# Values of an attention layer, projected token-major instead of transposed

**Profile.** The page is one execution under the profiler, slowest core; times in us unless marked ns, Lnnn a source line. Parts: engine busy times, 40 slices in busy tenths (PEclk is TensorE's granted clock), DMA queues, the critical chain, the costliest instruction groups (busy, mean ns, idle before and its releaser), DMA issues.

```text
span 4062.4 us, 46502 instructions; the slowest of 8 cores (4057.4 to 4062.4 us)
## 1 busy us (share of the span) xinstructions
PE 3102.4 (76%) x13711; PEld 1225.6 (30%) x13923; DVE 1832.3 (45%) x2772; ACT 915.2 (23%) x1089; POOL 267.8 (7%) x351
## 2 busy tenths in 40 slices
PE   2444425555555459999999999999999999999996
PEld 1111101111111114343334343433334344334432
DVE  4333354444444434445554444455544444443344
ACT  1333316666666201110001111100011111001100
POOL 1000000000000010000001000000011000001000
PEclk9755559999999669999999999999999999999995
DMA  1000000000000063323234332232234322224305
GB/s 34 16 17 21 11 0 1 1 1 1 1 1 1 11 62 32 32 32 32 32 32 46 40 41 32 32 32 32 32 37 51 39 32 32 32 32 44 35 1 156
DMA packets 254443, 116.10 MB, mean 29 GB/s; under 512 B 233592, under 2 KB 233592, under 8 KB 254208
## 3 DMA queue, kind: packets, MB, share of 16 engines
q0 software_dynamic: 245248, 87.87, 20.5%
q1 hardware_dynamic: 8960, 25.24, 2.0%
HBM read 191.40 MB, written 8.39 MB: 49 GB/s over the span
## 4 chain that ended last, share of the span: by engine, by line
PE 66%; ACT 14%; DVE 9%; issue 7%; DMA 1%; DVEq 1%; POOL 0%; ACTq 0%; SPq 0%; POOLq 0%
PE p_xu L824 19%; PE p_xg L815 19%; PE p_d L857 18%; ACT pTs L639 12%; PE p_st L628 4%; PE p_t L415 2%; DVE acc L865 1%; PE p_pj L315 1%; DVE gbuf L839 1%; DMA out<-o 1%; PE p_pj L298 1%; DVE v_aug L356 1%; PE p_t L348 1%; DVE o L908 1%; DVE acc L721 1%
## 5 line engine op out<-in xcount | busy, mean ns | idle before, releaser
L857 PE MATMUL p_d<-gbuf,wdbuf 128*128 128x512 bf16 x3449 | 828.8, 378 | 70.6 <-DVE acc L865 39.7
L815 PE MATMUL p_xg<-xnh_fm,wgbuf 128*128 128x512 bf16 x3449 | 836.5, 383 | 28.2 <-DMA wdbuf<-w_down 24.1
L824 PE MATMUL p_xu<-xnh_fm,wubuf 128*128 128x512 bf16 x3450 | 828.0, 380 | 3.7
L834 ACT ACTIVATE sgt<-p_xg 128x512 bf16<-128x512 f32 x440 | 262.7, 597 | 2175.5 <-PE p_xg L815 1597.1
L839 DVE TENSOR_TENSOR gbuf<-sgt,p_xu 128x512 bf16<-128x512 bf16 x440 | 302.6, 688 | 976.1 <-PE p_xu L824 976.1
L865 DVE TENSOR_TENSOR acc<-acc,p_d 128x512 f32<-128x512 f32 x896 | 616.8, 688 | 258.0 <-PE p_d L857 244.2
L639 ACT ACTIVATE pTs<-p_st,bias 128x2048 bf16<-128x2048 f32 x256 | 503.6, 1967 | 338.2 <-PE p_st L628 328.6
L815 PEld LDWEIGHTS p_xg<-xnh_fm,wgbuf 128*128 128x128 bf16 x3520 | 346.4, 99 | 448.1 <-issue 40.6
L824 PEld LDWEIGHTS p_xu<-xnh_fm,wubuf 128*128 128x128 bf16 x3520 | 345.4, 98 | 418.9 <-issue 7.0
L857 PEld LDWEIGHTS p_d<-gbuf,wdbuf 128*128 128x128 bf16 x3520 | 284.9, 96 | 610.0 <-issue 390.6
L628 PE MATMUL p_st<-q_fm,k_fm 64*128 64x512 bf16 x1024 | 162.8, 393 | 312.8 <-ACT pTs L639 312.4
(11 more groups left out here) (202 smaller groups left out, 1152.2 us busy)
## 6 DMA issues: line engine op xcount, KB each, us to landing
wgbuf<-w_gate POOLq DMA_DIRECT2D x88, 256.0 KB, 13.2
wubuf<-w_up POOLq DMA_DIRECT2D x88, 256.0 KB, 14.3
wdbuf<-w_down POOLq DMA_DIRECT2D x88, 256.0 KB, 15.3
x_tm<-x SPq DMA_DIRECT2D x16, 512.0 KB, 3.8
x<-x SPq DMA_DIRECT2D x16, 512.0 KB, 4.6
out<-o SPq DMA_DIRECT2D x16, 512.0 KB, 5.3
wgbuf<-sw_gate POOLq DMA_DIRECT2D x22, 256.0 KB, 10.4
wubuf<-sw_up POOLq DMA_DIRECT2D x22, 256.0 KB, 11.0
```

The source lines that it names most:

```text
L815: emit("tensor", lambda te, buf=buf, loc=loc, c=c, tg=tg: te.matmul(p_xg[:, :], wgbuf[buf][:, loc * 1024 + c * 128: loc * 1024 + c * 128 + ...
L824: emit("tensor", lambda te, buf=buf, loc=loc, c=c, tg=tg: te.matmul(p_xu[:, :], wubuf[buf][:, loc * 1024 + c * 128: loc * 1024 + c * 128 + ...
L834: emit("scalar", lambda s, ss=ss: s.activation(sgt[ss][:], p_xg[:, :], AF.Silu), waits=[("t", t_xg), sgt_free[ss]], incs=[("s", 1)])
L857: first=(li == 0), last=(li == len(grp) - 1): te.matmul(pb[:, :], wdbuf[buf][:, li * 1024 + dc * 128: li * 1024 + dc * 128 + 128], gbuf[bu ...
```

**Starting point.**

| | before |
|---|---|
| device time, median of 3 runs | 4165.16 us |
| lowest and highest run | 4066.76 and 4183.53 us |
| the profiled execution: its time, and the span of its slowest core | 4063.94 us, 4062.4 us |
| TensorE busy with matmuls | 3102.4 us (76%) |
| VectorE busy | 1832.3 us (45%) |
| ScalarE busy | 915.2 us (23%) |

**Reference program.**

```python
def holo_linear(x, basis, phase, amp):          # HARMONICS = 32, DIM = 1024
    resonance = jnp.einsum('bli,hi->blh', x, basis)
    w = amp * jnp.cos(phase)
    return jnp.einsum('blh,oh->blo', resonance, w)
...
q = split_heads(holo_linear(x, basis_q, phase_q, amp_q))   # 16 heads of 64
k = split_heads(holo_linear(x, basis_k, phase_k, amp_k))
v = split_heads(holo_linear(x, basis_v, phase_v, amp_v))
attn = jnp.einsum('bhqd,bhkd->bhqk', q, k) * scale
attn = jax.nn.softmax(attn, axis=-1)
out = jnp.einsum('bhqk,bhkd->bhqd', attn, v)
...
xn = _layernorm(x, axis=-1)
x = x + attention(xn) + experts(xn)     # 8 experts, 2 of them per token, and a shared one
```

**Modification.** The value matmul swaps its operands: 128 tokens of the harmonics are the stationary side and 512 value features the moving one, so the result has tokens on the partitions. One strided eviction per matmul puts eight heads into their 65-column slots; ScalarE and VectorE take them in turn, as for q and k. The staging tile, the transposes and the small copies go. In the tile loop the eviction of the transposed low part moves from ScalarE to VectorE.

```diff
-        for p in "qkv":
+        for p in "qk":
             for c8 in range(NC8):
...
-                    emit("scalar", lambda sc_, vs=vs, pb=p_pj[slot]: sc_.activation(
-                        v_stage[vs][:, :], pb[:, :], AF.Copy),
-                        waits=[("t", t_pr), vstage_free[0]], incs=[("s", 1)])
...
-                    for tt in range(4):
...
-                        emit("tensor", lambda te, vs=vs, tt=tt, ps=ps: te.transpose(
-                            ps[:, 0:128], v_stage[vs][:, tt * 128:(tt + 1) * 128],
-                            ident_bf[:]),
-                            waits=[("s", s_vst)] + t1_free[slot2], incs=[("t", 1)])
...
-                        for half in range(2):
...
-                                 v_.tensor_copy(
-                                     v_aug[:, itok * NHEAD * 65 + h * 65:
-                                           itok * NHEAD * 65 + h * 65 + 64],
-                                     ps[:, half * 64: half * 64 + 64]),
...
+        for tt in range(4):
+            itok = tg * 4 + tt
+            for dhalf in range(2):
+                slot = pjflip[0]
+                pjflip[0] = (pjflip[0] + 1) % 4
+                emit("tensor", lambda te, tt=tt, dhalf=dhalf, pb=p_pj[slot]: te.matmul(
+                    pb[:, :], res_sm["v"][:, tt * 128:(tt + 1) * 128],
+                    wT["v"][:, dhalf * 512:(dhalf + 1) * 512],
+                    start=True, stop=True),
+                    waits=[("s", s_res_all), pj_free[slot]], incs=[("t", 1)])
...
+                vdst = bass.AP(v_aug, itok * NHEAD * 65 + dhalf * 8 * 65,
+                               [[NHEAD * 65 * NT, 128], [65, 8], [1, 64]])
...
+                if slot % 2 == 0:
+                    emit("scalar", lambda sc_, vdst=vdst, psrc=psrc:
+                         sc_.activation(vdst, psrc, AF.Copy),
+                         waits=[("t", t_pr)], incs=[("s", 1)])
...
+                else:
+                    emit("vector", lambda v_, vdst=vdst, psrc=psrc:
+                         v_.tensor_copy(vdst, psrc),
+                         waits=[("t", t_pr)], incs=[("v", 1)])
...
                 else:
-                    emit("scalar", lambda sc_, c=c, ps=ps: sc_.activation(
-                        xnl_t[:, c * 128:(c + 1) * 128], ps[:, 0:128], AF.Copy),
-                        waits=[("t", t_now)], incs=[("s", 1)])
-                t1_free[slot] = [("s", cnt["s"])]
+                    emit("vector", lambda v_, c=c, ps=ps: v_.tensor_copy(
+                        xnl_t[:, c * 128:(c + 1) * 128], ps[:, 0:128]),
+                        waits=[("t", t_now)], incs=[("v", 1)])
+                    t1_free[slot] = [("v", cnt["v"])]
```

More of the change, by code:

```diff
@@ L239, in build_nc @@
     res_sm = {p: sb(f"res_sm_{p}", [HARM, 512], BF16, st1) for p in "qkv"}
-    _vs0 = sb("v_stage0", [128, 512], BF16, st1)
-    v_stage = [_vs0, _vs0]
     x_tm = [sb(f"x_tm{b}", [128, D], F32, st1) for b in range(2)]
@@ L290, in build_nc @@
     rsm_free = {p: ("t", 0) for p in "qkv"}
-    vstage_free = [("t", 0)]
     pjflip = [0]
@@ L320, in emit_proj_tg @@
                 rsm_free[p] = ("t", t_pr)
[L321 to L331, removed]
-                             v_.tensor_copy(
[L333 to L336, removed]
-                else:
-                    vs = 0
-                    emit("scalar", lambda sc_, vs=vs, pb=p_pj[slot]: sc_.activation(
-                        v_stage[vs][:, :], pb[:, :], AF.Copy),
-                        waits=[("t", t_pr), vstage_free[0]], incs=[("s", 1)])
-                    pj_free[slot] = ("s", cnt["s"])
-                    s_vst = cnt["s"]
-                    for tt in range(4):
-                        itok = tg * 4 + tt
-                        slot2 = tt % 2
-                        ps = p_t1[slot2]
-                        emit("tensor", lambda te, vs=vs, tt=tt, ps=ps: te.transpose(
-                            ps[:, 0:128], v_stage[vs][:, tt * 128:(tt + 1) * 128],
-                            ident_bf[:]),
-                            waits=[("s", s_vst)] + t1_free[slot2], incs=[("t", 1)])
-                        t_vt = cnt["t"]
-                        for half in range(2):
-                            h = 2 * c8 + half
-                            emit("vector", lambda v_, itok=itok, h=h, half=half, ps=ps:
-                                 v_.tensor_copy(
-                                     v_aug[:, itok * NHEAD * 65 + h * 65:
-                                           itok * NHEAD * 65 + h * 65 + 64],
-                                     ps[:, half * 64: half * 64 + 64]),
-                                 waits=[("t", t_vt)], incs=[("v", 1)])
-                        t1_free[slot2] = [("v", cnt["v"])]
-                    vstage_free[0] = ("t", cnt["t"])
@@ new lines, in emit_proj_tg @@
+                dst = q_fm if p == "q" else k_fm
+                if slot % 2 == 0:
+                    emit("scalar", lambda sc_, dst=dst, c8=c8, tg=tg, pb=p_pj[slot]:
+                         sc_.activation(
+                             dst[:, c8 * T + tg * 512: c8 * T + tg * 512 + 512],
+                             pb[:, :], AF.Copy),
+                         waits=[("t", t_pr)], incs=[("s", 1)])
+                    pj_free[slot] = ("s", cnt["s"])
+                else:
+                    emit("vector", lambda v_, dst=dst, c8=c8, tg=tg, pb=p_pj[slot]:
+                         v_.tensor_copy(
+                             dst[:, c8 * T + tg * 512: c8 * T + tg * 512 + 512],
+                             pb[:, :]),
+                         waits=[("t", t_pr)], incs=[("v", 1)])
+                    pj_free[slot] = ("v", cnt["v"])
@@ new lines, in emit_proj_tg @@
+        for tt in range(4):
[8 more added lines that the diff above has]
+                    waits=[("s", s_res_all), pj_free[slot]], incs=[("t", 1)])
+                t_pr = cnt["t"]
+                rsm_free["v"] = ("t", t_pr)
+                vdst = bass.AP(v_aug, itok * NHEAD * 65 + dhalf * 8 * 65,
+                               [[NHEAD * 65 * NT, 128], [65, 8], [1, 64]])
+                psrc = (lambda pb=p_pj[slot]: bass.AP(
+                    pb, 0, [[512, 128], [64, 8], [1, 64]]))()
+                if slot % 2 == 0:
+                    emit("scalar", lambda sc_, vdst=vdst, psrc=psrc:
+                         sc_.activation(vdst, psrc, AF.Copy),
+                         waits=[("t", t_pr)], incs=[("s", 1)])
+                    pj_free[slot] = ("s", cnt["s"])
+                else:
+                    emit("vector", lambda v_, vdst=vdst, psrc=psrc:
+                         v_.tensor_copy(vdst, psrc),
+                         waits=[("t", t_pr)], incs=[("v", 1)])
+                    pj_free[slot] = ("v", cnt["v"])
@@ L423, in build_nc @@
                         waits=[("t", t_now)], incs=[("s", 1)])
+                    t1_free[slot] = [("s", cnt["s"])]
                 else:
-                    emit("scalar", lambda sc_, c=c, ps=ps: sc_.activation(
-                        xnl_t[:, c * 128:(c + 1) * 128], ps[:, 0:128], AF.Copy),
-                        waits=[("t", t_now)], incs=[("s", 1)])
-                t1_free[slot] = [("s", cnt["s"])]
+                    emit("vector", lambda v_, c=c, ps=ps: v_.tensor_copy(
+                        xnl_t[:, c * 128:(c + 1) * 128], ps[:, 0:128]),
+                        waits=[("t", t_now)], incs=[("v", 1)])
+                    t1_free[slot] = [("v", cnt["v"])]
         hilo_free[hb] = ("t", cnt["t"])
```

**Outcome.** The edit saved 2.6% of the run time.

| | before | after |
|---|---|---|
| device time, median of all runs | 4118.46 us (10 runs) | 3962.82 us (9 runs) |
| lowest and highest run | 4065.38 and 4329.96 us | 3959.43 and 4138.01 us |
| profiled execution: time, span of its slowest core | 4063.94 us, 4062.4 us | 3964.42 us, 3962.9 us |
| start of the first exponential of the attention, same core | 589.02 us | 486.86 us |
| from there to the end | 3473.4 us | 3476.0 us |

The ratio of the times is 0.974, 95% interval 0.9728 to 0.9752: faster by 2.6%. In some executions the cores of a die are granted less clock in the experts; the ratio leaves those out, and for the experiments, made on two chips where single pairs of cores were also granted less, I compare the first stage on all eight cores and the spans of the undisturbed ones, those without that loss.

A forecast was written before the change was run, and what follows sets the result against it. The prediction took the first stage's serial value relay, with engines working one behind the other, as the cost on the path: 4063.9 - 104 (four groups) - 2 (low part) = 3958 us, range 3943 to 4075.

The forecast's parts named there:

- The stretch: First stage, first value matmul to VectorE's next tile: 30.8 us before, put at 4.6 us after, saving about 26 us per group.
- The query projection: First stage: already has the new form with contiguous writes, 263.47 to 267.46 us, 4.0 us, taken as price for the values.
- All of it was on the path: First stage: nothing of the next tile can pass the value copies in VectorE's program order, so all 104 us count.
- 104 us for four stretches: First stage, value projection: about 26 us saved in each of four groups, 104 us.
- 2 us for the low part: First-stage tile loop: moving 128 low-part evictions from ScalarE (278 ns) to VectorE saves about 2 us in all.
- an estimate of 264 ns for a copy: Low-part eviction on VectorE: 128 columns put between 193 ns for 64 columns and 690 ns for 512.
- A lower clock in the experts: Expert stage, over half of the span, bound by TensorE: less granted clock, a 117 us loss, gives about 4075 us.
- Strided writes: Value evictions into 65-wide head slots: could cost more than contiguous ones, but not enough to eat the saving.
- five times the time: Value evictions: strided writes would have to be five times as slow to eat the saving.
- one relay: First stage, values: eight rounds per group of one ScalarE eviction, four transposes and eight 193 ns copies, all counted as gone.
- VectorE idles longer for TensorE than it works on the copies: First stage, value copies: after each 193 ns copy VectorE was said to wait for TensorE longer than it works.

**Why the prediction was right.**

**The main cause.** The kernel became 2.6% faster (ratio 0.974, 0.9728 to 0.9752) because the values no longer pass VectorE as 256 copies of 64 columns. I take as the end of the first stage the start of VectorE's reduction over the queries, as the mean of the eight cores. With the new token-major matmul, no transposes and no staging, but each result taken by eight 64-column VectorE copies, the first stage ended at 534.7 us, against 548.4 us before: 13.7 us less. With one strided 512-column VectorE eviction in place of the eight it ended at 460.0 us: another 74.7 us less, for nothing but the width of the copies and so their number. With ScalarE taking every second of them, which is the changed kernel, it ended at 446.3 us: another 13.8 us. The three make the 102.1 us. The order matters to the split: with staging and transposes kept, but staged once per group in place of eight times and taken by wide copies, the stage ended at 489.0 us, 59.5 us less than before, and leaving transposes and staging out was then worth 28.9 us (to 460.0 us). The 13.7 us are also net of a loss: the narrow copies got slower when they read the float32 result directly, 226 ns in place of 193 ns, which is 8.4 us over 256 copies.

**The stretch was sized right.** I read the price of the value projection as the time from a group's first value matmul to VectorE's first instruction for the next tile. In the second group it was 30.8 us; I forecast 4.6 us, and 4.8 us were measured, 26 us less. The query projection, already in the new form (4.0 us), was a fair price for the new value projection.

**All of it was on the path.** In VectorE's program the next tile's reduction stands behind the last value copy, and in both traces it starts 0.17 us after it. So the 106 us of the forecast, 104 us for four stretches and 2 us for the low part, came out as 102.2 us at the start of the attention's first exponential. The other 2.7 us between that and the 99.5 us by which the profiled spans differ went in the attention and the experts (3473.4 to 3476.0 us), at the same granted clock. The forecast of 3958 us missed the measured 3962.82 us by 4.8 us.

**The low part: at most half of what I gave it.** I gave 2 us to moving its evictions from ScalarE (278 ns each) to VectorE, from an estimate of 264 ns for a copy. The copy took 225 ns, but with the low part put back on ScalarE the first stage was only 1.1 us longer, less than the cores differ among themselves. The estimate drew a line from a bf16 copy to a float32 one; and a shorter copy bought little, since copies there start about every 0.43 us behind the transposes on either engine.

**What I feared.** A lower clock in the experts could have eaten the gain. In the profiled execution it stayed 0.96 from the first exponential on; in the execution of 4138.01 us, where four cores were granted about 0.87 over the whole span, the fear came true. Strided writes could have cost more: they took 694 ns against 691 ns. That they would eat the saving at five times the time was too low a bound: with four evictions of 0.69 us on each engine in a group, 26 us would be 6.5 us more for each, some ten times by these rows.

**What I had not separated.** My forecast named staging, transposes and copies as one relay and counted all of it as gone. That was enough for the sum, but it did not say which part costs, and single repairs are worth little: merging each two copies gave 23.7 us, and hiding the waits by staging one chunk ahead gave 19.2 us. In the first, VectorE waited 1.5 us per chunk for the relay; in the second it copied every 0.365 us with few pauses. Each repair left the other part of the serial stretch standing.

**A row misread.** I wrote that VectorE idles longer for TensorE than it works on the copies. The row says 67.6 us idle against 49.5 us busy, but TensorE ended only 39.8 us of the idle time. Most of the 67.6 us is not waiting for the relay at all: at least 0.17 us stand between any two of these copies, some 43.5 us over 256, and staging one chunk ahead took away only 19.3 us, down to 48.3 us. Read rightly, the row already points to the number of copies: their busy time and these gaps make 93 of its 117 us.

The Trainium skill, page "Perfetto Trace Analysis", section "Optimizing Scalar/DVE Operations", says that each ScalarE and VectorE instruction carries a data-access overhead, and that grouping into larger operations can raise throughput if the engine is saturated. This case agrees: with VectorE going from copy to copy, 64 narrow copies took 25.6 us in a group, and eight wide evictions of the same columns on the same engine 7.3 us (247.90 to 255.20).

**What to carry to other kernels.**

Before you speed up a layout change (staging, transpose, small copies), see whether swapping the matmul's operands gives the layout directly, and then count the evictions that are left on the engine that the next step waits behind: without wide evictions the swap alone was worth 13.7 of 102 us here. A serial relay between engines has to be priced by the time from its first instruction to the first one behind it, since shortening one link leaves the others standing. Before you call idle time a wait, take off the gap that stands between two instructions of that engine anyway (0.17 us here). A sister projection that already has the new form was a good price list.

**What the runs showed of the hardware that was not expected.**

VectorE reads a bf16 PSUM tile at about twice the rate of a float32 one: copies of 64, 128 and 512 bf16 columns took 193, 225 to 228 and 428 ns (about 0.5 ns a column), and of 64 and 512 float32 columns 226 and 694 ns (about 1.04 ns a column). Both lines, drawn on to no columns, leave some 160 ns (an estimate from these rows). So 64 float32 columns cost a third of 512, and 64 bf16 columns 45%. A further 0.17 us stands between two of these copies. The Trainium skill, page "VectorE: DVE Perf Modes", section "The perf-mode tier table (the rule you actually need)", gives copies from PSUM a speed-up of at most two; the bf16 rows agree with that.
